# Preparing the first sweep of a graph kernel: row statistics on two engines, degree one-hots on three, degree roots on VectorE

## The chip, the cores and the metric

The program runs on one core of one Trainium2 chip. The time is device microseconds from start to end of the one launch. A profiled execution has its own time, and its trace gives a span, from the first instruction to the last.

## What is computed

The reference takes 50,000 rows x of 64 numbers and 50,000 edges (src, dst, weight, 16 edge numbers), dst sorted. Its first half, where the change lies, is:

```python
def _L0_gnn_ref(emb, edge_attr, edge_index):
    deg = segment_sum(edge_attr, dst, num_segments=N)
    dinv = where(deg > 0, rsqrt(deg), 0.0)
    w = dinv[src] * edge_attr * dinv[dst]
    x = emb
    out = x * alpha                      # alpha = 1 / 4
    for _ in range(3):
        x = segment_sum(x[src] * w[:, None], dst, num_segments=N)
        out = out + x * alpha
    return out

h = maximum(_layernorm(x), 0.0)
x = x + _L0_gnn_ref(h, edge_weight, edge_index)
h = maximum(_layernorm(x), 0.0)
x = x + _L1_gnn_ref(h, edge_index, edge_attr_16, ...)
```

The second half, an attention over each row's edges with a gated update, is not touched.

## The kernel before

The rows of x lie in SBUF as `bigt`, 392 tiles (`NT`) of 128 rows, 66 words apart, and are worked on in place. 784 steps (`STEPS`) of up to 128 edges cover the edges, 7 steps (`B`) make a batch, and there are 112 batches (`NQ`). Eight tiles make a group (`GC`), and there are 49 groups (`NC`). Five instruction streams are written out by hand, one for each engine, and meet at semaphores only. On DVE (VectorE) the helper `link` makes each instruction wait for its own end; instructions without it follow each other freely.

The part up to the first sweep goes like this.

- **Loads.** SP (SyncE) loads dst, weights and src, the small matrices, and then x in 7 chunks of 56 tiles (L387 to L392).
- **Lists.** DVE makes `sel` (L1090, L1091), PE (TensorE) turns the edge lists into steps with it (L828), and DVE makes from that `drel`, which says for each edge slot which row of its tile it goes to, the weights in three bf16 pieces (L1118 to L1126) and the lookup tables `seln` (L1134).
- **Statistics.** `shape_x` makes a bn_stats of each tile, in loops of eight (L1069). Each writes six words per row: count, mean, and count times variance, for two halves of the row. `norm_all` (L1143 to L1156) turns them into `rstd` and `shift`, with one root on ACT (ScalarE, L627).
- **Relu.** When `x_shaped` is given, ACT makes the 392 normed tiles in place (L634).
- **Degrees.** At the same time DVE makes the one-hots of a batch, 128 x 896 bf16, in one tensor_tensor (L1167) into one of four buffers `hotb`, and PE multiplies its seven steps by the weights (L846). `deg_used` counts PE's batches and holds DVE back by four. DVE sums the three pieces (L1172 to L1174), PE turns the result (L851), ACT copies it out of PSUM as `degT` (L637, L639), and PE sums by tile (L856).
- **Roots.** DVE takes the degree from PSUM (L1178, L1179), ACT makes the square root (L641), and DVE makes `dinv`, `dinv2`, `root` and `dlast` (L1182 to L1186).
- **First table.** DVE multiplies each group by `dinv` (L1192) into one of four buffers, and SP stores the group to `t_y[0]` in DRAM (L404).
- **Tables.** DVE makes the tables of offsets and waits that PE, POOL and ACT follow in the sweeps (L1205 to L1255), with two small products on PE between them (L859, L862). `tables` is counted up when they are ready.

Then come three sweeps. POOL (GpSimd) gathers source rows by indirect DMA, 392 in a sweep (L511), DVE makes f32 one-hots (L1374), PE multiplies (L885), and ACT scales and stores the next table (L659, L662). The first gather waits until all of `t_y[0]` is in DRAM. In the first two sweeps DVE also sorts src between the one-hots. POOL has nothing to do between L541, where it spreads a bias over the partitions, and the first gather.

Of the kernel before, what the change touches and what calls it, by code (L numbers as in the profile page):

```python
# [7 lines left out]
I32 = mybir.dt.int32  # L8
U32 = mybir.dt.uint32
# [4 lines left out]
P = 128  # L14
# [23 lines left out]
XC = 7  # L38
PAD_KEY = 60000
# [20 lines left out]
def build(nc, x, src, dst, edge_attr, edge_weight, W_att1, b_att1, W_att2, b_att2, W_lin, b_lin,  # L60
          W_ih, b_ih, W_hh, b_hh, out):
    with ExitStack() as ctx:
# [111 lines left out]
        seln = [scr[0:NQ, k * NT:(k + 1) * NT] for k in range(B)]  # L174
        degT = scr[0:NQ, B * NT:B * NT + B * P]
# [60 lines left out]
        sel_ready, sel_used, row_used = sem("sel_ready"), sem("sel_used"), sem("row_used")  # L236
        row_ready, tops_ready, tops_used = sem("row_ready"), sem("tops_ready"), sem("tops_used")
# [116 lines left out]
        def _(sp):  # L354
# [51 lines left out]
            sp.wait_ge(tables, 2)  # L406
# [102 lines left out]
        def _(pool):  # L509
# [31 lines left out]
            pool.partition_broadcast(bias_n[:, :], nrow[0:1, :]).then_inc(w_done, 1)  # L541
            pool.wait_ge(src_listed, 1)

            for k in range(3):
# [7 lines left out]
                for c in range(NC):  # L552
# [9 lines left out]
                    if c == 3 and k == 0:  # L562
                        pool.wait_ge(tables, 1)
# [45 lines left out]
        def _(act):  # L609
# [15 lines left out]

            act.wait_ge(sq_ask, 1)
# [17 lines left out]
            act.wait_ge(tables, 1)  # L644
# [146 lines left out]
        def _(pe):  # L791
# [32 lines left out]
            for c in range(4):  # L824
                pe.wait_ge(sel_ready, c + 1)
# [4 lines left out]
            mm.then_inc(sel_used, 1)  # L830
# [4 lines left out]
            mm.then_inc(row_used, 1)  # L835
            pe.wait_ge(row_ready, 1)
            for k in range(B):
                mm = T.matmul(ps[7][0:NQ, k:k + 1], nt_row[0:1, k * NQ:(k + 1) * NQ], ones[0:1, 0:1], start=True, stop=True)
            mm.then_inc(row_used, 1)

            pe.wait_ge(row_ready, 2)
            pe.sem_inc(deg_used, 4)
            for q in range(NQ):
                pe.wait_ge(deg_hot, q + 1)
# [23 lines left out]
            pe.wait_ge(tables, 1)  # L868
# [143 lines left out]
        def _(dve):  # L1012
# [76 lines left out]
            for c in range(4):  # L1089
                link(v.tensor_scalar(sel[c], iota_s[0:RT, :], lo_c[:, c:c + 1], None, ALU.is_ge))  # L1090
                v.scalar_tensor_tensor(out=sel[c], in0=iota_s[0:RT, :], scalar=hi_c[:, c:c + 1], in1=sel[c], op0=ALU.is_lt,  # L1091
                                       op1=ALU.mult).then_inc(sel_ready, 1)
# [5 lines left out]

            for c in range(XC - 2):
                shape_x(c)  # L1100
# [16 lines left out]
            dve.wait_ge(sel_used, 1)  # L1117
# [9 lines left out]
            dve.wait_ge(row_used, 1)  # L1127
            link(v.tensor_copy(two(et_row), psum[0:1, 6 * 512:8 * 512].rearrange("p (h w) -> p h w", h=2)[:, :, 0:NT]))
            link(v.tensor_tensor(nt_row, iota_s[0:1, :], et_row, ALU.subtract))
            dve.sem_inc(row_ready, 1)  # L1130
            dve.wait_ge(row_used, 2)
# [4 lines left out]
            dve.sem_inc(row_ready, 1)  # L1136
            for c in range(XC - 2, XC):
                shape_x(c)
            dve.wait_ge(bn, NT)
# [36 lines left out]
            dve.wait_ge(deg_done, 1)  # L1176
            deg = ps[4][:, 0:NT]
            link(v.tensor_scalar(dlast, deg, 0.0, None, ALU.is_gt))  # L1178
            link(v.tensor_scalar(dinv2, deg, TINY, None, ALU.max))  # L1179
            dve.sem_inc(sq_ask, 1)  # L1180
            dve.wait_ge(sq_given, 2)
            link(v.reciprocal(dinv, root))  # L1182
# [4 lines left out]
            for g in range(NC):  # L1187
                m = g % 4
                dve.wait_ge(h_done, GC * (g + 1))
                if g >= 4:  # L1190
                    dve.wait_ge(y_first[m], 16 * (g // 4))
# [481 lines left out]
```

## Time and profile before

| what | value |
|---|---|
| median of 3 runs | 3561.13 us (3560.88 to 3561.18) |
| the profiled execution, its own time | 3560.0 us |
| its span | 3558.2 us |
| busy: PE, PEld, DVE, ACT, POOL | 65%, 58%, 61%, 32%, 66% |
| chain that ended last: POOL, DMA, PE, DVE, ACT | 35%, 13%, 11%, 7%, 2% |
| first gather of the first sweep starts | 345.15 us |

Times inside a trace are microseconds from the start of the span. A busy share is an average over the whole span, and the parts of this kernel have different limits. The chain is followed back from the last instruction, at each step to what released it.

### The profile page before, as it was taken

The page shows a single profiled execution, that of the slowest core. Times are in us where ns is not written, and L with a number is a line of the kernel's source. Part 1 is how long each engine was busy: PE and PEld are TensorE (multiplying, and loading weights), DVE is VectorE, ACT ScalarE, POOL GpSimd, SP SyncE. Part 2 cuts the span into 40 slices and gives each one's busy share as a digit, 9 for nine tenths or more (in the row PEclk, how much of TensorE's full clock was granted, in tenths as well). Part 3 has the DMA queues.
Part 4 walks back from the last instruction along what each step waited for, and adds up shares of the span by engine and source line. Part 5 has one row for each costly group of instructions (what it writes and reads, how often), then busy time and mean ns, then how long its engine had stood idle before and what let it go on. Part 6 is the DMA issues. An engine that isn't in the chain of part 4 may idle for free.

```text
span 3558.2 us, 55082 instructions
## 1 busy us (share of the span) xinstructions
PE 2329.2 (65%) x11346; PEld 2071.7 (58%) x11347; DVE 2175.6 (61%) x7064; ACT 1134.1 (32%) x3773; POOL 2349.8 (66%) x2372
## 2 busy tenths in 40 slices
PE   3031778776787776777784666887666666666664
PEld 1021677776777775666674656776555555555553
DVE  7896755554555553998785222111677777777776
ACT  0292111111111111111113664111555555545553
POOL 0000777776777776777773777775677777777775
PEclk7555555555555555555555555555778777887777
DMA  7004811111111122676446999886111001111110
GB/s 154 0 1 147 87 52 53 50 52 42 53 50 53 52 58 59 180 213 171 136 148 186 261 264 241 204 200 173 25 25 24 24 24 24 25 24 24 24 23 16
DMA packets 457316, 322.22 MB, mean 91 GB/s; under 512 B 320146, under 2 KB 354447, under 8 KB 457139
## 3 DMA queue, kind: packets, MB, share of 16 engines
q1 hardware_dynamic: 243122, 176.17, 18.4%
q0 software_dynamic: 75328, 76.20, 10.0%
q10 hardware_dynamic: 138688, 68.17, 6.7%
q14 instruction: 151, 1.23, 0.1%
q8 instruction: 27, 0.44, 0.1%
HBM read 191.73 MB, written 136.45 MB: 92 GB/s over the span
## 4 chain that ended last, share of the span: by engine, by line
POOL 35%; issue 19%; DMA 13%; PE 11%; DVE 7%; ACT 2%; SPq 1%; POOLq 1%; ACTq 0%; DVEq 0%
POOL space L511 25%; POOL out_dram L515 11%; DMA space<-t_y,srct_i 6%; PE psum L933 6%; DMA space<-t_h 4%; PE psum L885 3%; DVE space L1374 3%; DVE big L1388 1%; DVE big L1387 1%; DVE work L1385 1%; DMA t_dst<-work 1%; DVE work L1384 1%; DMA space<-t_rel 1%; SPq L474 1%; SPq L472 0%
## 5 line engine op out<-in xcount | busy, mean ns | idle before, releaser
L511 POOL DMA_INDIRECT space<-t_y,srct_i x1176 | 1161.5, 988 | 633.2 <-issue 322.4
L885 PE MATMUL psum<-space 128*128 x4704 | 1089.8, 424 | 0.1
L885 PEld LDWEIGHTS psum<-space 128*128 128x128 f32 x4704 | 1028.7, 330 | 15.4 <-issue 0.2
L1374 DVE TENSOR_SCALAR space<-iota_n,drel,space 128x128 f32<-128x128 f32 x2352 | 642.4, 360 | 522.3 <-PE psum L887 512.4
L659 ACT ACTIVATE space<-psum,space 128x64 f32<-128x64 f32 x1176 | 257.4, 330 | 1362.8 <-PE psum L887 1362.7
L511 POOL DMA_INDIRECT big<-t_xr,lst x392 | 389.1, 993 | 177.2 <-issue 133.0
L515 POOL DMA_INDIRECT out_dram<-scr,lst x392 | 411.6, 1050 | 140.8 <-issue 118.3
L511 POOL DMA_INDIRECT space<-t_dst,lst x392 | 380.3, 970 | 119.4 <-issue 119.4
L933 PE MATMUL psum<-space 128*128 x1568 | 363.3, 424 | 0.0
L933 PEld LDWEIGHTS psum<-space 128*128 128x128 f32 x1568 | 342.8, 330 | 4.9
L961 PE MATMUL psum<-rhs,work 128*128 128x144 f32 x784 | 244.6, 409 | 146.6 <-ACT work L746 146.6
L883 PE MATMUL psum<-zeros_b 128*128 128x64 bf16 x336 | 78.0, 232 | 388.8 <-POOLq L566 218.0
L883 PEld LDWEIGHTS psum<-zeros_b 128*128 128x128 bf16 x336 | 35.2, 105 | 458.0 <-issue 457.8
L961 PEld LDWEIGHTS psum<-rhs,work 128*128 128x128 f32 x784 | 194.2, 294 | 160.9 <-issue 134.4
L980 PE MATMUL psum<-rhs_n,space 128*128 128x320 f32 x784 | 230.7, 444 | 30.9 <-ACT space L725 19.1
L1454 DVE TENSOR_SCALAR space<-space,node_of 128x896 f32<-128x896 bf16 x112 | 78.8, 704 | 251.9 <-DMA space<-t_rel 248.0
L1550 DVE TENSOR_TENSOR space<-psum,bias_n 128x320 f32<-128x320 f32 x392 | 190.5, 491 | 68.8 <-PE psum L980 53.5
L962 PE MATMUL psum<-rhs_e,work 113*128 113x144 f32 x784 | 228.7, 387 | 0.0
L980 PEld LDWEIGHTS psum<-rhs_n,space 128*128 128x128 f32 x784 | 144.4, 191 | 102.2 <-ACT space L725 32.6
L962 PEld LDWEIGHTS psum<-rhs_e,work 113*128 113x128 f32 x784 | 191.1, 287 | 0.0
L949 PE MATMUL psum<-ident,space 128*128 128x128 f32 x392 | 71.1, 336 | 171.0 <-DMA space<-t_dst,lst 171.0
L949 PEld LDWEIGHTS psum<-ident,space 128*128 128x128 f32 x392 | 54.4, 170 | 197.4 <-issue 186.0
(373 smaller groups left out, 2896.3 us busy)
## 6 DMA issues: line engine op xcount, KB each, us to landing
t_y<-space ACTq DMA_DIRECT2D x147, 256.0 KB, 2.3
space<-t_h SPq DMA_DIRECT2D x113, 256.0 KB, 2.9
work<-t_y SPq DMA_DIRECT2D x98, 256.0 KB, 2.9
space<-t_rel SPq DMA_DIRECT2D x112, 224.0 KB, 3.9
space<-t_y,srct_i POOLq DMA_INDIRECT x1176, 2.4
t_dst<-space ACTq DMA_DIRECT2D x57, 256.0 KB, 4.3
t_dst<-work ACTq DMA_DIRECT2D x56, 256.0 KB, 4.4
t_y<-space SPq DMA_DIRECT2D x49, 256.0 KB, 2.1
```

Of the source, the lines that this page charges most:

```text
L511: pool.indirect_dma_start(out=dst_ap, out_offset=None, in_=table, in_offset=bass.IndirectOffsetOnAxis(ap=idx, axis=0)).then_inc(s, 16)
L515: pool.indirect_dma_start(out=table, out_offset=bass.IndirectOffsetOnAxis(ap=idx, axis=0), in_=src_ap, in_offset=None, bounds_check=bound, ...
L659: S.activation(Y[m][:, i * D:(i + 1) * D], acc[:, (GC * m + i) * D:(GC * m + i + 1) * D], ACT.Copy, scale=scale[:, bass.ds(c, 1)]).then_in ...
L883: T.matmul(acc[:, bass.ds(off[2 * B], D)], zeros_b, zeros_b[:, 0:D], start=True, stop=False)
L885: T.matmul(acc[:, bass.ds(off[B + i], D)], hotf[m][:, i * P:(i + 1) * P], ring_w[:, bass.ds(off[i], D)], start=False, stop=False)
L933: T.matmul(acc[:, bass.ds(off[i], D)], hotf[m][:, i * P:(i + 1) * P], ring_h[:, bass.ds(off[B + i], D)], start=False, stop=False)
L949: mm = T.transpose(psT[i // 4][:, (i % 4) * P:(i % 4 + 1) * P], G4[k][:, i * WG:i * WG + P], ident[:, :])
L961: T.matmul(o, ftS[h][:, i * P:(i + 1) * P], rhs1[:, :], start=True, stop=False)
L962: T.matmul(o, eaT[h][:, :], rhs_e[:, i * H1:(i + 1) * H1], start=False, stop=True).then_inc(at_h, 1)
L980: T.matmul(banks[i % 3][:, 0:5 * D], ftG[k % 2][:, i * P:(i + 1) * P], rhs_n[:, :], start=True, stop=True).then_inc(gr_m, 1)
L1374: v.tensor_scalar(hotf[m][:, i * P:(i + 1) * P], iota_n[:, :], drel[:, c:c + 1], wst[:, c:c + 1], ALU.is_equal, ALU.mult).then_inc(s.hot, 1)
L1550: v.tensor_tensor(gates[k % 2][:, i, :], banks[i % 3][:, 0:5 * D], bias_n[:, :], ALU.add).then_inc(gr_p, 1)
```

## The change

- ACT makes the statistics of 14 of the 56 tiles of each chunk: for each tile a Copy onto itself with a sum per row, for 14 tiles together two small instructions that write the mean (into both halves' word) and its negative, and then for each tile a Square of the row minus its mean, with a sum per row, into the first half's word. DVE sets the second half's word of these tiles to zero once, and makes bn_stats of the other 42 tiles, written out without a loop.
- Every fourth batch of degree one-hots (q = 3, 7, ... 111) is made by POOL, in seven tensor_scalar of 128 x 128. DVE makes the other three in its old form.
- `degT` is copied out of PSUM by DVE, and the inverse root is made on DVE by a shift, a subtraction from a constant and three steps of Newton's method. ACT has no part in it.
- `dinv` is made first, then the 49 products. `root`, `dinv2` and `dlast` come behind them. The tables that need no degree are moved ahead of `deg_done`; the tables of the later exchange pass are put behind the first four batches of one-hots of the first sweep (`edge_tables`).
- `seln` and `degT` lie in other memory, semaphores are merged and renumbered.

```diff
+XA = 14
+XD = NT // XC - XA
...
+        degT = hotf[0][0:NQ, :]
+        x_junk = edge_s[:, 0:XA * D]
+        x_sum = edge_s[:, XA * D:XA * D + XA]
+        x_neg = edge_s[:, XA * D + XA:XA * D + 2 * XA]
+        newton = hotf[3][:, 0:NT]
...
-            sp.wait_ge(tables, 2)
+            sp.wait_ge(tables, 1)
             sp.dma_start(kx[0:96, :], src[0:96 * 512].rearrange("(p j) -> p j", j=512)).then_inc(ld_key, 16)
...
             pool.partition_broadcast(bias_n[:, :], nrow[0:1, :]).then_inc(w_done, 1)
+            pool.wait_ge(lists_ready, 6)
+            for q in range(3, NQ, 4):
+                pool.wait_ge(deg_used, q + 1)
+                for i in range(B):
+                    pool.tensor_scalar(hotb[3][:, i * P:(i + 1) * P], iota_nb, drel[:, q * B + i:q * B + i + 1], None,
+                                       ALU.is_equal).then_inc(pool_hot, 1)
             pool.wait_ge(src_listed, 1)
...
+            for c in range(XC):
+                act.wait_ge(ld_x[c], 16 + 16 * int(c == XC - 1))
+                own = [(i, c * NT // XC + XD + i) for i in range(XA)]
+                for i, n in own:
+                    S.activation(bigt[:, n, 0:D], bigt[:, n, 0:D], ACT.Copy, accum_out=x_sum[:, i:i + 1]).then_inc(x_stat, 1)
+                act.wait_ge(x_stat, (2 * c + 1) * XA + 2 * c)
+                six = stats[:, own[0][1] * 6:own[0][1] * 6 + XA * 6].rearrange("p (t h w) -> p t h w", h=2, w=3)
+                S.activation(six[:, :, :, 1], x_sum.unsqueeze(2).to_broadcast([P, XA, 2]), ACT.Copy, scale=1.0 / D).then_inc(x_stat, 1)
+                S.activation(x_neg, x_sum, ACT.Copy, scale=-1.0 / D).then_inc(x_stat, 1)
+                act.wait_ge(x_stat, (2 * c + 1) * XA + 2 * c + 2)
+                for i, n in own:
+                    S.activation(x_junk[:, i * D:(i + 1) * D], bigt[:, n, 0:D], ACT.Square, bias=x_neg[:, i:i + 1],
+                                 accum_out=stats[:, 6 * n + 2:6 * n + 3]).then_inc(x_stat, 1)
+
             act.wait_ge(sq_ask, 1)
             S.activation(shift[:, :], rstd[:, :], ACT.Sqrt).then_inc(sq_given, 1)
...
-            act.wait_ge(deg_turned, 1)
-            S.copy(degT[:, 0:512], ps[2][0:NQ, :]).then_inc(deg_copied, 1)
-            act.wait_ge(deg_turned, 2)
-            S.copy(degT[:, 512:B * P], ps[3][0:NQ, 0:B * P - 512]).then_inc(deg_copied, 1)
-            act.wait_ge(sq_ask, 2)
-            S.activation(root, dinv2, ACT.Sqrt).then_inc(sq_given, 1)
...
             for q in range(NQ):
-                pe.wait_ge(deg_hot, q + 1)
+                if q % 4 == 3:
+                    pe.wait_ge(pool_hot, B * (q // 4) + B)
+                else:
+                    pe.wait_ge(deg_hot, 3 * (q // 4) + q % 4 + 1)
...
-            pe.wait_ge(tables, 1)
+            pe.wait_ge(tables, 2)
...
                 dve.wait_ge(ld_x[c], 16 + 16 * int(c == XC - 1))
-                with dve.Fori(c * NT // XC // 8, (c + 1) * NT // XC // 8) as t:
-                    for i in range(8):
-                        n = 8 * t + i
-                        v.bn_stats(stats[:, bass.ds(n * 6, 6)], big[:, bass.ds(n * W2, D)]).then_inc(bn, 1)
+                for n in range(c * NT // XC, c * NT // XC + XD):
+                    v.bn_stats(stats[:, n * 6:n * 6 + 6], bigt[:, n, 0:D]).then_inc(bn, 1)
...
             dve.wait_ge(w_done, 3)
+            dve.wait_ge(x_stat, XC * (2 * XA + 2))
             norm_all(1)
...
             with dve.Fori(0, NQ // 4) as t:
-                for k in range(4):
+                for k in range(3):
                     q = 4 * t + k
                     dve.wait_ge(deg_used, 4 * t + k + 1)
...
+            dve.wait_ge(deg_turned, 1)
+            v.tensor_copy(degT[:, 0:512], ps[2][0:NQ, :]).then_inc(deg_copied, 1)
+            dve.wait_ge(deg_turned, 2)
+            v.tensor_copy(degT[:, 512:B * P], ps[3][0:NQ, 0:B * P - 512]).then_inc(deg_copied, 1)
...
+            link(v.memset(kx[:, :], PAD_KEY))
+            dve.sem_inc(tables, 1)
+            dve.wait_ge(deg_done, 1)
+            deg = ps[4][:, 0:NT]
+            link(v.tensor_scalar(dlast, deg, 0.0, None, ALU.is_gt))
+            link(v.tensor_scalar(dinv2, deg, TINY, None, ALU.max))
+            link(v.tensor_scalar(root.bitcast(U32), dinv2.bitcast(U32), 1, None, ALU.logical_shift_right))
+            link(v.tensor_scalar(root.bitcast(I32), root.bitcast(I32), -1.0, float(0x5F3759DF), ALU.mult, ALU.add))
+            for _ in range(3):
+                link(v.tensor_tensor(newton, root, root, ALU.mult))
+                link(v.scalar_tensor_tensor(out=newton, in0=newton, scalar=-0.5, in1=dinv2, op0=ALU.mult, op1=ALU.mult))
+                link(v.scalar_tensor_tensor(out=root, in0=newton, scalar=1.5, in1=root, op0=ALU.add, op1=ALU.mult))
+            link(v.tensor_tensor(dinv, root, dlast, ALU.mult))
...
+            link(v.scalar_tensor_tensor(out=root, in0=root, scalar=0.25, in1=dinv2, op0=ALU.mult, op1=ALU.mult))
+            link(v.tensor_tensor(dinv2, dinv, dinv, ALU.mult))
+            link(v.tensor_scalar(dlast, dinv, 0.25, None, ALU.mult))
             dve.wait_ge(tops_used, 1)
...
                 hots(b // NQ, b % NQ)
+                if b == 3:
+                    edge_tables()
```

Where the instructions stand now, at the places that the prediction speaks of.

POOL between its last constants and the first gather, before:

```order
L530 IOTA iota_n 128x128
L532 IOTA work 128x512
L533 IOTA limit 128x1
L535 IOTA node_of 128x1
L538 ISA
L538 ISA w2bc<-space 128x144
L539 ISA b2c<-row 128x1
L541 ISA bias_n<-space 128x320
L511 DMA space<-t_y,srct_i 128x64 x32
```

and changed:

```order
L542 IOTA limit 128x1
L544 IOTA node_of 128x1
L547 ISA
L547 ISA w2bc<-space 128x144
L548 ISA b2c<-row 128x1
L550 ISA bias_n<-space 128x320
L555 ISA
L555 TENSOR_SCALAR space<-space,drel 128x128 x196
L520 DMA space<-t_y,srct_i 128x64 x32
```

196 tensor_scalar, in 28 batches of seven, now stand ahead of the first gather.

DVE from the end of the degree one-hots to the first products, before:

```order
L1172 COPY space<-psum 128x784
L1173 TENSOR_TENSOR space<-space,psum 128x784
L1174 TENSOR_TENSOR space<-space,psum 128x784
L1178 TENSOR_SCALAR space<-psum 128x392
L1179 TENSOR_SCALAR space<-psum 128x392
L1182 RECIPROCAL scr<-space 128x392
L1183 TENSOR_TENSOR scr<-scr,space 128x392
L1184 TENSOR_TENSOR space<-scr 128x392
L1185 TENSOR_SCALAR space<-space 128x392
L1186 TENSOR_SCALAR space<-scr 128x392
L1192 TENSOR_TENSOR space<-big,scr 128x512 x49
L1205 CAST tl<-lst 1x784
```

and changed, from the last sum of the three pieces to the copies of the turned degrees (L1219, L1221):

```order
L1199 TENSOR_TENSOR space<-space,psum 128x784
L1210 CAST tl<-lst 1x784
L1211 CAST space<-lst 1x784
L1212 TENSOR_SCALAR scr<-tl 1x112x7
L1213 TENSOR_SCALAR scr<-space 1x112x7
L1214 TENSOR_SCALAR scr<-tl 1x112
L1215 TENSOR_SCALAR scr<-scr 1x112
L1216 TENSOR_SCALAR tl<-space 1x112
L1217 TENSOR_SCALAR scr<-tl 1x112
L1219 COPY space<-psum 112x512
L1221 COPY space<-psum 112x384
L1222 MEMSET tl 1x1
```

Table work that stood behind the 49 products now stands in front of them, and eight instructions of it stand ahead of the copies.

DVE around the 49 products, changed:

```order
L1243 SCALAR_TENSOR_TENSOR space<-space 128x392
L1244 SCALAR_TENSOR_TENSOR space<-space 128x392
L1245 TENSOR_TENSOR scr<-space 128x392
L1251 TENSOR_TENSOR space<-big,scr 128x512 x49
L1255 SCALAR_TENSOR_TENSOR space<-space 128x392
L1256 TENSOR_TENSOR space<-scr 128x392
L1257 TENSOR_SCALAR space<-scr 128x392
L1260 SCALAR_TENSOR_TENSOR lst,count<-psum,limit,ones 128x112 x2
L1264 TENSOR_SCALAR lst<-psum 1x128
L1265 CAST lst<-psum 1x128
L1408 TENSOR_SCALAR space<-iota_n,drel,space 128x128 x7
```

Seven instructions stand between the last product and the first one-hot of the sweep (L1408), where before there were some fifty.

## Rows read from the trace of the kernel before

**Rows 1.** Timeline of POOL, the first gather: start us, us, instruction [idle before <-releaser].
```profile
345.15 1.31 POOL L511 DMA_INDIRECT space<-t_y,srct_i  x1 [239.74 <-DMA t_y<-space]
```
**Rows 2.** Waits of POOL's gathers, 350 to 820 us: us in total, times, longest.
```profile
POOL space L511 <- PE psum L887: 1.2, 4, 0.3
```
**Rows 3.** Timeline of DVE up to the first gather.
```profile
27.41 1.41 DVE L1069 BATCH_NORM_STATS2 work<-big  x6 [1.34 <-DMA big<-in_x_dram]
...
103.27 0.25 DVE L1111 COPY space<-space 1x192 f32<-1x192 f32 x1
...
121.80 0.23 DVE L1135 CAST space<-iota_n 128x128 bf16<-128x128 f32 x1
...
151.97 0.85 DVE L1143 TENSOR_TENSOR space<-work 128x392 f32<-128x392 f32 x1
...
160.49 112.32 DVE L1167 TENSOR_TENSOR space<-space 128x896 bf16<-128x896 bf16 x112 [0.46 <-DVE space L1156]
273.26 0.97 DVE L1172 COPY space<-psum 128x784 f32<-128x784 f32 x1 [0.44 <-PE psum L846]
...
298.90 0.57 DVE L1178 TENSOR_SCALAR space<-psum 128x392 f32<-128x392 f32 x1 [22.66 <-PE psum L856]
...
305.36 2.50 DVE L1192 TENSOR_TENSOR space<-big,scr 128x512 f32<-128x512 f32 x4
...
342.02 0.55 DVE L1205 CAST tl<-lst 1x784 int32<-1x784 f32 x1
...
345.66 0.06 DVE L1213 MEMSET tl<- 1x1 int32 x1
```
**Rows 4.** Timeline of ACT, same columns.
```profile
160.44 129.90 ACT L634 ACTIVATE big<-big,space  x392 [3.64 <-DVEq L1161]
```
**Rows 5.** Groups by line: the degree one-hots: count, busy us, mean ns of one.
```profile
L1167 DVE TENSOR_TENSOR space<-space 128x896 bf16<-128x896 bf16 x112 | 112.3, 1082 | 0.5 <-DVE space L1156 0.5
```
**Rows 6.** Windows: stretch, us, busy PE, PEld, DVE, ACT, POOL, clock, DMA, GB/s.
```profile
68.00:74.00 6.00, 0.00 (x0) 0.00 (x0) 5.10 (x23) 0.00 (x0) 0.00 (x0) 0.50 1.14 222
```
**Rows 7.** Timelines of DVE and ACT elsewhere: the nearest relatives of the new statistics.
```profile
1805.31 1.11 DVE L1406 BATCH_NORM_STATS2 tl<-big 128x6 f32<-128x64 f32 x8
2601.37 0.08 DVE L1487 DVE_READ_ACCUMULATOR space<-psum,w2bc 128x1 f32 x1
2611.48 0.20 ACT L752 ACTIVATE scr<-scr 128x14 f32<-128x14 f32 x1
2611.71 1.78 ACT L755 ACTIVATE scr<-space,scr 128x64 f32<-128x64 f32 x7
```
**Rows 8.** Timeline of PE: one degree batch, the turning, the sums by tile.
```profile
161.64 0.35 PE L846 MATMUL psum<-space 128*128 128x3 bf16 x7 [43.29 <-DVE space L1167]
...
276.35 1.74 PE L851 MATMUL psum<-ident,space 128*112 128x128 f32 x7 [3.13 <-DVEq L1175]
291.23 7.63 PE L856 MATMUL psum<-scr 112*128 112x392 f32 x14 [13.14 <-ACT scr L639]
```
**Rows 9.** Timeline of POOL: a constant that is read and written.
```profile
9.44 0.29 POOL L524 TENSOR_SCALAR_AFFINE_SELECT ident<-ident 128x128 f32<-128x128 f32 x1 [0.17 <-POOL ones L522]
```
**Rows 10.** Timelines of DVE and POOL, 405 to 409 us.
```profile
405.82 0.42 DVE L1285 TENSOR_TENSOR work<-work 128x256 f32<-128x256 f32 x1
406.15 0.42 DVE L1286 TENSOR_TENSOR work<-work 128x256 f32<-128x256 f32 x1
405.74 1.65 POOL L511 DMA_INDIRECT space<-t_y,srct_i  x1 [0.31 <-issue]
407.69 0.95 POOL L511 DMA_INDIRECT space<-t_y,srct_i  x1 [0.30 <-issue]
```
**Rows 11.** Timelines of DVE and POOL, 1470 to 1473 us.
```profile
1470.65 0.69 DVE L1385 TENSOR_TENSOR work<-work,space 128x512 f32<-128x512 f32 x1
1471.38 0.69 DVE L1387 SCALAR_TENSOR_TENSOR big<-big,work 128x512 f32<-128x512 f32 x1
1470.88 1.28 POOL L511 DMA_INDIRECT space<-t_y,srct_i  x1 [0.30 <-issue]
```

More of the change, by code:

```diff
@@ L173, in build @@
         sel = [scr[0:RT, c * STEPS:(c + 1) * STEPS] for c in range(4)]
-        seln = [scr[0:NQ, k * NT:(k + 1) * NT] for k in range(B)]
-        degT = scr[0:NQ, B * NT:B * NT + B * P]
+        seln = [space[0:NQ, 4 * B * P + 4 * GW + k * NT:4 * B * P + 4 * GW + (k + 1) * NT] for k in range(B - 1)]
+        seln.append(hotf[3][0:NQ, NT + P // 2:2 * NT + P // 2])
+        degT = hotf[0][0:NQ, :]
[3 more added lines that the diff above has]
+        newton = hotf[3][:, 0:NT]
         degs = hotf[2][:, 0:STEPS]
@@ L1135, in _ @@
             link(v.tensor_copy(iota_nb, iota_n[:, :]))
[L1136 removed]
+            dve.sem_inc(lists_ready, 1)
             for c in range(XC - 2, XC):
                 shape_x(c)
[L1139 removed]
+            dve.wait_ge(bn, XC * XD)
             def norm(s6, s, d, q, var):
@@ L1175, in _ @@
             dve.sem_inc(deg_summed, 1)
[L1176 to L1182, printed above, removed]
-            link(v.tensor_tensor(dinv, dinv, dlast, ALU.mult))
-            link(v.tensor_tensor(dinv2, dinv, dinv, ALU.mult))
-            link(v.tensor_scalar(root, root, 0.25, None, ALU.mult))
-            link(v.tensor_scalar(dlast, dinv, 0.25, None, ALU.mult))
[L1187 to L1191, printed above, removed]
-                v.tensor_tensor(Y[m][:, :].rearrange("p (i w) -> p i w", w=D),
-                                bigt[:, g * GC:(g + 1) * GC, 0:D],
-                                dinv[:, g * GC:(g + 1) * GC].unsqueeze(2).to_broadcast([P, GC, D]), ALU.mult).then_inc(y_made, 1)
             nt_i, et_i = int_r
@@ L1223, in _ @@
             dve.sem_inc(tops_ready, 1)
+            link(v.memset(kx[:, :], PAD_KEY))
[11 more added lines that the diff above has]
+            link(v.tensor_tensor(dinv, root, dlast, ALU.mult))
+            for g in range(NC):
+                m = g % 4
+                dve.wait_ge(h_done, GC * (g + 1))
+                if g >= 4:
+                    dve.wait_ge(y_first[m], 16 * (g // 4))
+                v.tensor_tensor(Y[m][:, :].rearrange("p (i w) -> p i w", w=D),
+                                bigt[:, g * GC:(g + 1) * GC, 0:D],
+                                dinv[:, g * GC:(g + 1) * GC].unsqueeze(2).to_broadcast([P, GC, D]), ALU.mult).then_inc(y_made, 1)
+            link(v.scalar_tensor_tensor(out=root, in0=root, scalar=0.25, in1=dinv2, op0=ALU.mult, op1=ALU.mult))
+            link(v.tensor_tensor(dinv2, dinv, dinv, ALU.mult))
+            link(v.tensor_scalar(dlast, dinv, 0.25, None, ALU.mult))
             dve.wait_ge(tops_used, 1)
@@ L1256, in _, with edge_tables @@
-            dve.sem_inc(tables, 1)
+            def edge_tables():
+                dve.wait_ge(tops_used, 3)
+                link(v.tensor_copy(rel_s[:, 0:4 * P], ps[5][0:4 * 28, :]))
+                dve.sem_inc(rel_copied, 1)
+                link(v.tensor_copy(rel_s[:, 4 * P:B * P], ps[6][0:4 * 28, 0:3 * P]))
+                dve.sem_inc(rel_copied, 1)
+                link(v.tensor_scalar(last_i, last_i, float(NC - 1), float(GC * P), ALU.min, ALU.mult))
+                link(v.tensor_copy(st_r[:, :, 21], last_i))
+                turn_2 = row_t[0:1, 0:NQ].bitcast(I32)
+                link(v.tensor_copy(last_i, by7(et_row)[:, :, B - 1]))
+                link(v.tensor_scalar(last_i, last_i, 3, None, ALU.logical_shift_right))
+                link(v.tensor_copy(prev_i[:, 1:NQ], last_i[:, 0:NQ - 1]))
+                link(v.tensor_tensor(turn_i, last_i, prev_i, ALU.subtract))
+                for n, t in enumerate((last_i, prev_i)):
+                    link(v.tensor_scalar(same_i, t, 3, 9, ALU.bitwise_and, ALU.logical_shift_left))
+                    link(v.tensor_scalar(same_i, same_i, -float(IDLE), None, ALU.add))
+                    link(v.tensor_tensor(same_i, same_i, turn_i, ALU.mult))
+                    link(v.tensor_scalar(st_r[:, :, 18 + n], same_i, float(IDLE), None, ALU.add))
+                link(v.tensor_scalar(turn_2, turn_i, float(IDLE - NOTHING), float(NOTHING - IDLE), ALU.mult, ALU.add))
+                link(v.tensor_tensor(st_r[:, :, 22], st_r[:, :, 19], turn_2, ALU.add))
+                link(v.tensor_scalar(same_i, prev_i, -float(NC), float(GC * P), ALU.add, ALU.mult))
+                link(v.tensor_tensor(same_i, same_i, turn_i, ALU.mult))
+                link(v.tensor_scalar(st_r[:, :, 20], same_i, float(DUMMY), None, ALU.add))
```

67 lines of the change are left out of this document (24 added, 43 removed).

## The prediction, made before the changed kernel ran

> **What bounds the kernel now.** I began with POOL's timeline and its waits. Its first gather starts at 345.15, after a wait of 239.7 us for the table `t_y[0]` to be in DRAM [rows 1]. Inside the first sweep POOL waits for PE 1.2 us in all; the rest of its idle time is a gap of 0.3 us ahead of each gather [rows 2, 10]. So the sweep runs at POOL's pace, and what moves the first gather moves the end by as much. All of the change lies in front of that gather, so one number is wanted: when the first gather starts.
>
> The timelines of DVE, ACT and PE up to there give the chain. Statistics run from 27.41 to 151.97, with 18.7 us of list work between 103.27 and 121.99, and the norm leads to the first one-hot at 160.49 [rows 3]; Relu on ACT starts beside it [rows 4]. The 112 one-hots take 112.3 us, 1.003 each, without idle; PE needs 0.35 us for a batch [rows 3, 8]. Relu takes 129.9 us, so ACT is free to copy the degrees only at 290.3 [rows 4], although PE had turned them by 278.1 [rows 8]: the reader is to see that ACT costs the chain some 12 us there. The degrees are back at 298.9, the products run from 305.36 to 342.1 (36.7 us, paced by the stores), and the gather follows 3.1 us later [rows 1, 3]. The stages are 160.5 us up to the one-hots, 112.8 to PE's last batch, 32.1 to the first product, 36.7 and 3.1.
>
> **Statistics.** x arrives at 222 GB/s [rows 6]. A chunk of 56 tiles is 1.835 MB, so one lands each 8.27 us, the first at 27.4, where DVE stops waiting for it [rows 3], and the fifth at 60.5. DVE's bn_stats without a loop are eight in 1.11 us, 0.13 each [rows 7], against 0.27 in the loop (280 in the 75.9 us from 27.41 to 103.27). A chunk's 42 take 5.5 us, so DVE waits for x, ends the fifth chunk at 66.0, does its 18.7 us of list work, and has the last 84 at 95.6. That alone would save 56 us. DVE hardly needs ACT's help any more, but it now waits for ACT before the norm. ACT makes for each tile a Copy, a Square with one pointer operand, and two accumulator reads. The nearest ACT row gives 0.24 us a piece (seven in 1.78, overlapping) [rows 7]; a Copy without a pointer I take lower, at 0.17. No ACT accumulator read is in the trace: the lower bound is DVE's 0.08, the upper the smallest ACTIVATE, 0.20 [rows 7]; I take the middle, 0.14. Per chunk that is 14 x (0.17 + 0.24 + 0.28) + 0.7 for the two small instructions and their waits = 10.4 us; seven from 27.4 on end at 100.2. Norm and root take 8.5 us as before. **One-hots and Relu start at 108.7**, 51.8 us earlier. At the lower bound DVE decides and it is 104.1; with Copy and Square both at the pace of Relu in place, 0.33 (392 in 129.9) [rows 4], and 0.20 per read, a chunk is 15.5 us and it is 144.
>
> **One-hots.** If POOL does its seven within the time of DVE's three, four batches take 3.0 us and not 4.0. The nearest row for POOL is the affine_select of the same tile, 0.29 us [rows 9]; I take 0.30, so 2.1 for seven, with ends of 0.20 and 0.50. [...]
>
> What decides is whether POOL gets to read while DVE works. The gather at 405.74 took 1.65 us, its neighbour 0.95 [rows 10]. The surplus of 0.70 is the time from about 0.12 us after its start to 406.57, the end of the second of two DVE instructions that each read two SBUF tensors and that overlap (0.42 long, 0.33 apart). At 1470.88 a gather took 1.28; here the DVE instructions do not overlap, and the surplus of 0.33 runs from the same point to the end of the first only [rows 11]. So POOL's read waits until such an instruction ends, and if the next overlaps it, for that too; DVE is not stretched. L1167 reads `iota_nb` and `drel_b`, both in SBUF, and its instructions are 1.08 us long and 1.003 apart [rows 3, 5]: they overlap. POOL's tensor_scalar reads SBUF as well. Hence POOL stands still while DVE makes its three.
>
> The Trainium skill ("SBUF — State Buffer", section "Who interferes with whom") speaks against the change too: whoever issues first has the shared pair for the whole instruction and the other fully blocks. By that a POOL instruction would also hold up DVE, which no row here shows; it would make a round of four batches up to 0.3 us longer and the end up to 8 us later.
>
> A round then goes: POOL ends batch 4t+3, PE takes it until 0.42 us, POOL starts 4t+7 at 0.54 and gets one instruction in, PE takes 4t+4, DVE starts 4t+8 at 0.85 and is through its three at 3.94. It can't go on, since PE stands before 4t+7. POOL's other six end at 5.74. **A round is 5.74 us** where DVE alone took 4.01. DVE makes nine batches before it first stalls, so the stage is 9.0 + 2.1 + 0.4 + 26 x 5.74 = 160.7 us and not 112.8: 47.9 us lost, its end at 269.4.
>
> **Degrees to `dinv`.** Three sums, 3.0 us, then eight table instructions, 3.6 us (the same ones took 342.02 to 345.66) [rows 3]; the turning, 1.7 us on PE [rows 8], lies beside them. Then two copies on DVE, 1.2, PE's sums by tile, 7.6 [rows 8], with the other table work beside them, and 14 instructions of 128 x 392 at up to 0.57 [rows 3], 8.2 us. With handovers that is 23.8 us and not 32.1, so `dinv` stands at 293.2. Relu ends at 108.7 + 130 = 239: ACT is off the chain. The products take 36.7 and the way to the gather 3.1: **first gather at 333.0**, 12.2 us earlier. The terms: statistics -51.8, one-hots +47.9, degrees -8.3.
>
> **Behind the gather.** Seven short instructions, some 4 us, stand between the last product and the sweep's first one-hot, where some fifty stood. `edge_tables` adds what it took out, about 8 us, behind batch 3. POOL needs PE's first batches only after 32 gathers of 1.25 us, 40 us, and the fifth batch of one-hots then ends some 26 us behind the first gather. SP's key load keeps its place behind the 49 stores. I cost this at nothing; if the cover failed it would be those 8 us.
>
> The profiled execution took 3560.0 us, 1.1 less than the median of the runs shown. 3560.0 - 12.2 is 3547.8, so 3549 as a median. A measurement of this kernel can tell about 0.2%, 7.1 us, from no change.
>
> **The rivals.**
> *POOL reads freely.* A tensor_scalar might fetch in small pieces between DVE's instructions. Then a round is DVE's 3.01, the stage 84.8 us, `dinv` at 217.3, the products end at 254.0, still behind Relu, gather at 257.1: 88 us earlier, 3473. For it speaks that each L1167 has a wait ahead of it that might let POOL in; against it that these waits leave no gap.
> *POOL's price turns the sign.* From 0.38 us per tensor_scalar on, a round is over 6.2 us and the whole gain is gone. At 0.50 it is 3.94 + 6 x 0.50 = 6.9 us, 33 us more in all: 3582, slower. For it: the new instruction takes bf16 and a pointer, which the affine_select does not. Against it: that row moves as many elements, in f32. Accumulator reads at 0.20 work in the same sense and add 12 us.
> *Nothing is left*: a price near 0.35, or slow reads on ACT, and the sum is within 7 us of before.
>
> **How the numbers follow.** My case, one-hots taken in turn and POOL at about 0.3, has 0.45: 3549, with a range of its own from 3530 to 3562; 0.03 of it counts as the same. POOL reading freely has 0.20, slower 0.18, nothing left 0.17. So faster is 0.42 + 0.20 = 0.62, the same 0.20, slower 0.18. To leave out no more than 2 in 10 the range must take in the free case: from 3468, that case with a faster ACT, to 3572.
>
> **What would show it.** The last bn_stats near 95, ACT's last Square near 100; if that is later, my accumulator read is too cheap. POOL's tensor_scalar should have two kinds of lengths, about 0.3 us and, once in a batch, some 3 us that end with DVE's third one-hot. PE's batches should come in rounds of 5.7 us: rounds of 3.0 prove me wrong, rounds over 6.2 turn the sign. The first product at 293, the first gather at 333, and in the sweep the same waits as before; more wait for PE there would show that something behind the gather was late.

## The result, and the profile of the changed kernel

The changed kernel takes 3565.99 us (median of 20 runs, 3558.51 to 3570.28), the kernel before on the same chip 3558.63 (20 runs, 3552.59 to 3563.37). The ratio is 1.002, 95% interval 1.0013 to 1.0027: slower by about 7 us. Forecast was 3549, 12 us faster. The profiled execution took 3566.22 us, its span 3564.4.

POOL's timeline answers to [rows 1]. The columns are as there; the first rows are POOL's new tensor_scalar.

```profile
85.62 4.09 POOL L555 TENSOR_SCALAR space<-space,drel 128x128 bf16<-128x128 bf16 x7 [16.97 <-PEq L864]
108.45 8.20 POOL L555 TENSOR_SCALAR space<-space,drel 128x128 bf16<-128x128 bf16 x7 [18.74 <-PE psum L871]
117.15 6.21 POOL L555 TENSOR_SCALAR space<-space,drel 128x128 bf16<-128x128 bf16 x7 [0.50 <-PE psum L871]
123.86 6.21 POOL L555 TENSOR_SCALAR space<-space,drel 128x128 bf16<-128x128 bf16 x7 [0.50 <-PE psum L871]
...
284.91 4.06 POOL L555 TENSOR_SCALAR space<-space,drel 128x128 bf16<-128x128 bf16 x7 [0.50 <-PE psum L871]
352.96 1.29 POOL L520 DMA_INDIRECT space<-t_y,srct_i  x1 [63.99 <-issue]
```

The first gather starts at 352.96, 7.8 us later than before [rows 1]. A round is the making of four batches, three on DVE and one on POOL. It takes 6.71 us (123.86 - 117.15). POOL is busy in all of it but 0.50 us, so POOL sets the pace. Seven tensor_scalar with nothing beside them take 4.09 us, at the start, and 4.06, at the end: 0.58 apiece, where the sum had 0.30.

The timeline of DVE answers to [rows 3]:

```profile
27.48 5.40 DVE L1092 BATCH_NORM_STATS2 work<-big 128x6 f32<-128x64 f32 x42 [1.04 <-DMA big<-in_x_dram]
...
61.21 5.41 DVE L1092 BATCH_NORM_STATS2 work<-big 128x6 f32<-128x64 f32 x42 [3.59 <-DMA big<-in_x_dram]
66.52 0.23 DVE L1135 COPY space<-space 1x192 f32<-1x192 f32 x1
...
85.41 10.69 DVE L1092 BATCH_NORM_STATS2 work<-big 128x6 f32<-128x64 f32 x84
96.13 0.85 DVE L1167 TENSOR_TENSOR space<-work 128x392 f32<-128x392 f32 x1
...
104.67 9.29 DVE L1192 TENSOR_TENSOR space<-space 128x896 bf16<-128x896 bf16 x9 [0.47 <-DVE space L1180]
117.40 3.19 DVE L1192 TENSOR_TENSOR space<-space 128x896 bf16<-128x896 bf16 x3 [3.44 <-PE psum L871]
...
289.41 0.97 DVE L1197 COPY space<-psum 128x784 f32<-128x784 f32 x1 [7.78 <-PE psum L871]
...
305.21 0.57 DVE L1237 TENSOR_SCALAR space<-psum 128x392 f32<-128x392 f32 x1 [3.79 <-PE psum L881]
...
313.22 2.50 DVE L1251 TENSOR_TENSOR space<-big,scr 128x512 f32<-128x512 f32 x4
```

The norm starts at 96.13, right behind DVE's last bn_stats, with no wait for ACT. One-hots start at 104.67, 55.8 us earlier than before. The stage then ends at 289.4 after 184.7 us, where it took 112.8: 71.9 lost. From there to the first product are 23.8 us instead of 32.1, and from the product to the gather 39.7, as before. So -55.8 + 71.9 - 8.3 = +7.8.

ACT's groups by line for its share of the statistics, which no row of before could price (count, busy us, mean ns):

```profile
L652 ACT ACTIVATE space<-big,space 128x64 f32<-128x64 f32 x98 | 32.6, 333 | 0.2
L645 ACT ACTIVATE big<-big 128x64 f32<-128x64 f32 x98 | 23.4, 240 | 4.4 <-DMA big<-in_x_dram 4.4
L652 ACT ACTIVATION_READ_ACCUMULATOR space<-big,space 128x1 f32 x98 | 18.3, 186 | 0.0
```

PE's timeline, against [rows 8]. Between its groups it waits 5.80 us for POOL; a group of 28 is the four batches that then stand ready:

```profile
116.71 0.91 PE L871 MATMUL psum<-space 128*128 128x3 bf16 x28 [5.44 <-POOL space L555]
123.42 0.91 PE L871 MATMUL psum<-space 128*128 128x3 bf16 x28 [5.80 <-POOL space L555]
```

In the first sweep POOL waits for PE 1.5 us in all, against 1.2 [rows 2]:

```profile
POOL space L520 <- PE psum L912: 1.5, 5, 0.3
```

### One round, instruction by instruction

The first four instructions of POOL and the three of DVE in the round that starts at 117.15, from their timelines:

```profile
117.15 0.60 POOL L555 TENSOR_SCALAR space<-space,drel 128x128 bf16<-128x128 bf16 x1 [0.50 <-PE psum L871]
117.73 2.15 POOL L555 TENSOR_SCALAR space<-space,drel 128x128 bf16<-128x128 bf16 x1
119.86 1.19 POOL L555 TENSOR_SCALAR space<-space,drel 128x128 bf16<-128x128 bf16 x1
121.03 0.59 POOL L555 TENSOR_SCALAR space<-space,drel 128x128 bf16<-128x128 bf16 x1
117.40 1.09 DVE L1192 TENSOR_TENSOR space<-space 128x896 bf16<-128x896 bf16 x1 [3.44 <-PE psum L871]
118.41 1.08 DVE L1192 TENSOR_TENSOR space<-space 128x896 bf16<-128x896 bf16 x1
119.41 1.18 DVE L1192 TENSOR_TENSOR space<-space 128x896 bf16<-128x896 bf16 x1
```

Here "held" means that an instruction of POOL makes no progress while DVE's run. POOL's first is free. Its second is held while DVE's first and second run, to 119.49. There it gets in, although DVE's third has started, and that third is 0.09 us longer than its neighbours: it seems that POOL now holds up DVE a little. POOL's third ends 0.46 us behind DVE's third (120.59). The other four are free. So a round is 7 x 0.577 = 4.04, plus the hold, 1.55 in the second and 0.60 in the third, plus the 0.50 of hand-over: 6.7 us.

### The profile page after: what moved, and what is told of

It reads as the page before. It is cut to its first block, busy times and chain, and to the rows that moved or that the text cites. A ratio compares the mean times of both kernels' runs of the same rounds, so it can differ in the third digit from the quotient of the medians.

```text
span 3564.4 us, 54628 instructions
## 1 busy us (share of the span) xinstructions
PE 2318.5 (65%) x11346; PEld 2071.1 (58%) x11347; DVE 2108.8 (59%) x6951; ACT 1190.5 (33%) x4176; POOL 2526.5 (71%) x2568
## 4 chain that ended last, share of the span: by engine, by line
POOL 38%; issue 20%; DMA 16%; PE 7%; DVE 4%; SPq 3%; ACT 1%; POOLq 1%; ACTq 0%; DVEq 0%
POOL space L520 27%; POOL out_dram L524 11%; DMA space<-t_h 11%; DMA space<-t_y,srct_i 5%; PE psum L910 5%; SPq L483 1%; DVE space L1408 1%; SPq L481 1%; PE psum L958 1%; PE psum L1005 0%; PE psum L908 0%; SPq L485 0%; DVE big L1422 0%; DVE big L1421 0%; DVE work L1419 0%
## 5 line engine op out<-in xcount | busy, mean ns | idle before, releaser
L1408 DVE TENSOR_SCALAR space<-iota_n,drel,space 128x128 f32<-128x128 f32 x2352 | 646.6, 362 | 530.9 <-PE psum L912 522.5
L524 POOL DMA_INDIRECT out_dram<-scr,lst x392 | 420.8, 1073 | 141.1 <-issue 118.2
L555 POOL TENSOR_SCALAR space<-space,drel 128x128 bf16<-128x128 bf16 x196 | 171.6, 892 | 48.8 <-PE psum L871 31.8
```

The source lines that it names most:

```text
L524: pool.indirect_dma_start(out=table, out_offset=bass.IndirectOffsetOnAxis(ap=idx, axis=0), in_=src_ap, in_offset=None, bounds_check=bound, ...
L555: pool.tensor_scalar(hotb[3][:, i * P:(i + 1) * P], iota_nb, drel[:, q * B + i:q * B + i + 1], None, ALU.is_equal).then_inc(pool_hot, 1)
L1408: v.tensor_scalar(hotf[m][:, i * P:(i + 1) * P], iota_n[:, :], drel[:, c:c + 1], wst[:, c:c + 1], ALU.is_equal, ALU.mult).then_inc(s.hot, 1)
```

## The experiments

Ratios are to the kernel before on the same chip in the same hour, which took 3552.7 to 3557.9 us. **Theory:** POOL's tensor_scalar costs 0.58 us of itself, and with DVE's hold that makes POOL the bound; the other terms hold. **Rivals:** the price comes from the type or the pointer; the hold alone is to blame; one of the other terms was also wrong.

### What makes the tensor_scalar dear

Six kinds, six instructions of each (twelve of the last two together), in POOL's idle time ahead of the one-hots; the rest is the change.

```diff
+ probes = ((slot, iota_n, iota_n[:, 5:6], is_equal), (half, zeros_b, iota_n[:, 5:6], is_equal),
+           (slot, iota_n, 5.0, is_equal), (half, zeros_b, 5.0, is_equal),
+           (slot, iota_n, 5.0, add), (half, iota_n, iota_n[:, 5:6], is_equal))
+ for k in range(6): pool.tensor_scalar(dst_t[k], from_t, with_s, None, how)
```

> The changed kernel with 36 more tensor_scalar on POOL in its idle time before 68 us, six of each of six kinds, on unused memory, 128 x 128 each: f32 in and out compared with a pointer; bf16 in and out with a pointer; f32 with a constant; bf16 with a constant; f32 plus a constant; f32 in, bf16 out with a pointer. It asks what the 0.58 us are made of. If bf16 is what makes it dear, the first, third and fifth kind are near the 0.29 us of the affine_select and the second, fourth and sixth at 0.58; if the pointer does it, the first, second and sixth are dear; if it is tensor_scalar itself, all six are near 0.58. The time is that of the changed kernel, 3566 us.

POOL's timeline of that kernel:

```profile
27.84 3.51 POOL L558 TENSOR_SCALAR tl<-iota_n 128x128 f32<-128x128 f32 x6 [9.83 <-issue]
31.44 3.49 POOL L558 TENSOR_SCALAR tl<-zeros_b,iota_n 128x128 bf16<-128x128 bf16 x6
35.02 3.55 POOL L558 TENSOR_SCALAR tl<-iota_n 128x128 f32<-128x128 f32 x6
38.65 3.56 POOL L558 TENSOR_SCALAR tl<-zeros_b 128x128 bf16<-128x128 bf16 x6
42.29 7.17 POOL L558 TENSOR_SCALAR tl<-iota_n 128x128 f32<-128x128 f32 x12
```

The first four kinds take 3.49 to 3.56 us for six instructions, the last two 7.17 for twelve, whatever the type, the scalar (a pointer or a constant) or the operator. The rival of the type and the pointer falls: the same tile in f32 costs 0.58 to 0.61, twice the 0.29 of the affine_select [rows 9]. That affine_select also writes onto its own input, which no tensor_scalar here does; whether this has a part in the difference is open. (This kernel took 3562.48 us in its one run.)

### All one-hots on DVE

```diff
- for q in range(3, NQ, 4): ... pool.tensor_scalar(...)
- for k in range(3):
+ for k in range(4):
```

> The changed kernel with all 112 batches of one-hots made by DVE again, everything else kept. Theory (POOL's batches cost 184.7 us of one-hots where DVE alone needs 112.8, and nothing behind the first gather matters): one-hots start at 104.7 us as in the changed kernel, PE's last batch ends 112.8 later, the first gather starts at 281, 72 us earlier than in the changed kernel, and the time is about 3494 us. Rival (a later stage takes the gain back, or the first sweep is held up by tables and sort steps that now come later against the gathers): first gather at 281 too, but over 3510 us, with more waits of POOL for PE in the sweep.

3490.61 us, ratio 0.9815 (0.9795 to 0.9835). The same kernel again, with the kernel before beside it once more:

> The change with all one-hots on DVE, once more, so that it has five rounds beside the kernel before like the other kernels. Theory and rivals give what the first time gave: ratio 0.981 to 0.983 to the kernel before, first gather at 280.5.

3491.35 us, ratio 0.9813 (0.9800 to 0.9826). POOL's and DVE's timelines of the first:

```profile
105.10 112.30 DVE L1183 TENSOR_TENSOR space<-space 128x896 bf16<-128x896 bf16 x112 [0.47 <-DVE space L1171]
280.50 1.29 POOL L520 DMA_INDIRECT space<-t_y,srct_i  x1 [211.43 <-DMA t_y<-space]
```

The stage is 112.3 us again and the gather 72.5 us earlier than in the change (281.59 in the repeat, 1.1 later than expected). POOL's quarter cost what the rest of the change gained (64.7 us at the gather), and more.

### POOL's quarter alone

The kernel before with only the one-hots divided as in the change.

```diff
+ for q in range(3, NQ, 4): ... pool.tensor_scalar(hotb[3]..., is_equal)
- for k in range(4):
+ for k in range(3):
```

> The kernel before with POOL's quarter of the one-hots alone added. Theory: one-hots start at 160.5, take 184.7 us and end at 345; Relu is long done then, so the 12 us that the degree copies waited for ACT are saved; first product at 365, first gather at 405, about 3618 us. Rival (the loss in the changed kernel belongs to the combination, POOL being held up by the earlier start or by ACT's work): less than 30 us slower than before.

3613.88 us, ratio 1.0161 (1.0141 to 1.0181). The stage is 72.7 us longer (DVE's sums start at 345.97, before at 273.26), the gather 58.6 later, at 403.77. The 14 us between them are mostly ACT's: Relu had ended long before PE was through, so the degree copies waited no more. DVE's and POOL's timelines:

```profile
345.97 0.97 DVE L1181 COPY space<-psum 128x784 f32<-128x784 f32 x1 [7.79 <-PE psum L855]
403.77 1.30 POOL L511 DMA_INDIRECT space<-t_y,srct_i  x1 [58.24 <-issue]
```

### The hold taken away

DVE reads the ramp from PSUM, so its pass has one SBUF operand. POOL is left as it was. The ramp is the row of numbers 0 to 127 that each slot is compared with; in PSUM it is f32, in SBUF bf16.

```diff
+ v.tensor_copy(iota_ps, iota_n)          # once, iota_ps in PSUM
- v.tensor_tensor(hotb[k]..., iota_nb..., drel_b..., is_equal)
+ v.tensor_tensor(hotb[k]..., iota_ps..., drel_b..., is_equal)
```

> The changed kernel with one edit: DVE's one-hots read the row of numbers from PSUM, so that each has one SBUF input. POOL still makes every fourth batch. Theory (price and blocking are two terms: 7 x 0.58 us for POOL plus 2.15 us of blocking in a round of 6.71): the blocking goes, DVE waits for POOL, a round is 0.50 + 4.06 = 4.56 us, the first gather starts near 295 and the time is about 3508 us. Rival (POOL is slow for another reason than DVE's second SBUF input, for instance because any DVE work beside it slows it): rounds stay over 6 us and the time at 3566.

3505.56 us, ratio 0.9851 (0.9831 to 0.9871), gather at 294.90. POOL's timeline:

```profile
113.36 4.06 POOL L556 TENSOR_SCALAR space<-space,drel 128x128 bf16<-128x128 bf16 x7 [0.50 <-PE psum L872]
117.93 4.07 POOL L556 TENSOR_SCALAR space<-space,drel 128x128 bf16<-128x128 bf16 x7 [0.50 <-PE psum L872]
```

The hold is gone and a round is 4.57 us. It was 2.14 of the 6.71. But 4.57 is still more than the 4.01 that DVE needs for four batches alone: this kernel is 15 us slower than the one with all one-hots on DVE. Neither cause alone is to blame, and without the hold POOL's quarter still loses. The edit changes the ramp's type together with its memory. The holds in [rows 10] and [rows 11] stand beside f32 passes with both operands in SBUF, which speaks against f32 as what frees POOL; a bf16 ramp in PSUM was not run.

### Every seventh batch

From the price, POOL pays if its 4.06 + 0.50 us fit beside DVE's batches between two turns. With six of DVE's (6.0 us) they do. By the same estimate five (5.0 us) would do as well; that was not run. The waits are changed to match.

```diff
- for q in range(3, NQ, 4):      # POOL
+ for q in range(6, NQ, 7):
- for k in range(3): q = 4 * t + k ... hotb[k]      # DVE
+ for k in range(6): q = 7 * t + k ... hotb[k % 3]
```

The ramp that DVE reads in PSUM:

> The change with POOL making every seventh batch (from a buffer of its own, DVE cycling through the other three), and with the ramp that DVE reads in PSUM, so that DVE's pass has only one operand in SBUF. Seven tensor_scalar at 0.58 us are 4.1 us, six batches of DVE are 18.5 to 19 us. Theory (POOL pays once its batch is shorter than the time between its turns): a round of seven batches is DVE's six, about 19 to 20 us; four rounds and the rest make the stage about 97 us against 112.8, and 15 us less than with all one-hots on DVE: about 3475 us. Rival (each turn of POOL also stalls PE by a hand-over): a round is 4 us longer, about 3490 us.

3472.47 us, ratio 0.9764 (0.9750 to 0.9778). The rounds came out at 6 us (117.74 - 111.75), sixteen of them; the 19 to 20 us and the four rounds in the expectation were wrong, as they took the 3.1 us of three batches for one. Its stage of 97 us is what came. POOL's and DVE's timelines:

```profile
111.75 4.06 POOL L556 TENSOR_SCALAR space<-space,drel 128x128 bf16<-128x128 bf16 x7 [21.73 <-PE psum L872]
117.74 4.06 POOL L556 TENSOR_SCALAR space<-space,drel 128x128 bf16<-128x128 bf16 x7 [1.93 <-PE psum L872]
263.69 1.29 POOL L521 DMA_INDIRECT space<-t_y,srct_i  x1 [64.05 <-DMA t_y<-space]
104.98 95.89 DVE L1194 TENSOR_TENSOR space<-psum,space 128x896 bf16<-128x896 f32 x96 [0.47 <-DVE space L1182]
```

DVE's 96 batches take 95.89 us without idle; POOL waits 1.93 us a round and is off the path. The gather is 16.8 us earlier than with all on DVE. This is the fastest kernel of the study: 2.4% under the kernel before.

The same with the ramp in SBUF:

> The same, POOL on every seventh batch, but the ramp that DVE reads in SBUF, so that both of DVE's operands lie there as in the change. Theory (POOL gets no operand while DVE's two-operand passes run in a row, so its batch begins only where DVE stops): each round of seven batches loses most of POOL's 4.1 us and the hand-over again, the stage is up to 37 us longer than with the ramp in PSUM: about 3512 us. Rival (POOL gets in between DVE's instructions): no more than a microsecond a round, 3475 to 3480 us.

3519.49 us, ratio 0.9900 (0.9885 to 0.9915), gather at 311.34, 47.7 us behind its twin. The expectation of 37 was too small. POOL's timeline, first a batch of seven, then its second and third instruction together, then its third and fourth:

```profile
124.25 8.65 POOL L555 TENSOR_SCALAR space<-space,drel 128x128 bf16<-128x128 bf16 x7 [0.50 <-PE psum L871]
124.83 4.25 POOL L555 TENSOR_SCALAR space<-space,drel 128x128 bf16<-128x128 bf16 x2
126.96 4.21 POOL L555 TENSOR_SCALAR space<-space,drel 128x128 bf16<-128x128 bf16 x2
```

Beside six DVE passes in a row POOL gets in once in every two: three of its instructions take some 2.1 us each, the other four 0.58. The round is 9.15 us. Where one operand lies (with its type, as above) is worth 1.4%, with the same instructions.

### The statistics

All 56 on DVE, one-hots on DVE:

```diff
- XA = 14
+ XA = 0
```

> The change with all one-hots on DVE, and with all 56 instructions of the first norm's statistics on DVE too, written out one after the other (no share for ACT). The last chunk of x lands at the same time; DVE then still has the statistics that ACT took. Theory (DVE's own count of instructions decides when the norm starts, ACT's partial sums are never waited for): the first one-hot starts at 110.2 instead of 104.7 us, everything behind it keeps its distance, 5.5 us over the kernel with ACT's share: about 3496 us, first gather at 286. Rival (ACT's share is what the norm waits for): no difference, first one-hot at 104.7 and 3491 us.

3490.41 us, ratio 0.9823 (0.9809 to 0.9836). First one-hot at 109.83, gather at 286.13: by the trace, ACT's share is worth 4.7 us at the first one-hot and 4.5 to 5.6 at the gather. The norm and the gather came as the theory had it, but the time is the rival's 3491 and not the expected 3496: the times alone don't tell ACT's share from nothing. DVE's and POOL's timelines:

```profile
109.83 112.32 DVE L1167 TENSOR_TENSOR space<-space 128x896 bf16<-128x896 bf16 x112 [0.47 <-DVE space L1156]
286.13 1.29 POOL L520 DMA_INDIRECT space<-t_y,srct_i  x1 [215.85 <-DMA t_y<-space]
```

The kernel before with the loop written out and nothing else:

```diff
- with dve.Fori(c * NT // XC // 8, (c + 1) * NT // XC // 8) as t: ... bn_stats(...)
+ for n in range(c * NT // XC, (c + 1) * NT // XC):
+     v.bn_stats(stats[:, n * 6:n * 6 + 6], bigt[:, n, 0:D])
```

> The kernel before with nothing changed but the first norm's statistics written out as 56 instructions a chunk instead of a loop of eight. Theory (the loop around the statistics is what made the norm late, at 8 instructions in 1.11 us against 0.13 us for one in a row): the first one-hot starts at 110.2 instead of 160.5 us, everything behind it keeps its distance, about 50 us less: 3507 us against 3557, first gather at 295. Rival (only by sharing the statistics with ACT does the norm start early): first one-hot behind 130 us and 3525 us or more.

3501.54 us, ratio 0.9841 (0.9827 to 0.9854). DVE's timeline:

```profile
27.61 7.16 DVE L1067 BATCH_NORM_STATS2 work<-big 128x6 f32<-128x64 f32 x56 [1.20 <-DMA big<-in_x_dram]
...
87.31 14.22 DVE L1067 BATCH_NORM_STATS2 work<-big 128x6 f32<-128x64 f32 x112
...
110.09 112.31 DVE L1165 TENSOR_TENSOR space<-space 128x896 bf16<-128x896 bf16 x112 [0.47 <-DVE space L1154]
```

It is 0.128 us apiece against 0.27 in the loop. DVE's timeline of the kernel before shows two parts of it, eight instructions 0.23 us apart and then 0.29 us of idle:

```profile
126.74 1.84 DVE L1069 BATCH_NORM_STATS2 work<-big  x8 [0.29 <-issue]
128.87 1.84 DVE L1069 BATCH_NORM_STATS2 work<-big  x8 [0.29 <-issue]
```

So most of the cost lies between the eight and not at the loop's end; in the loop each has its addresses from registers, written out it has them as constants. Whether that is the reason was not tried apart from the loop. The 50.4 us at the first one-hot, nine tenths of the 55.8 that the change won there, come from writing the loop out, and need no ACT.

### The degrees

Copies and root on ACT as before, one-hots on DVE:

```diff
- v.tensor_copy(degT[:, 0:512], ps[2][0:NQ, :])
+ S.copy(degT[:, 0:512], ps[2][0:NQ, :])
- for _ in range(3): ... (Newton's steps on DVE, and the two instructions ahead of them)
+ S.activation(root, dinv2, ACT.Sqrt)
```

The edit also puts `dinv2`, `root` and `dlast` ahead of the products again, as in the kernel before.

> The change with all one-hots on DVE, and with the degree copies and the roots on ACT as in the kernel before. Theory (the 8.3 us that the prediction gave the degrees are real): the last Relu lies behind ACT's copies and its root's table again, the first product starts 8 us later (249.6 instead of 241.3), about 3499 us. Rival (DVE's chain costs what ACT's did): no difference, 3491 us.

3494.14 us, ratio 0.9842 (0.9829 to 0.9855). ACT's timeline:

```profile
104.53 129.90 ACT L657 ACTIVATE big<-big,space  x392 [3.64 <-DVEq L1184]
234.33 0.56 ACT L660 COPY space<-psum 112x512 f32<-112x512 f32 x1
```

The copies wait for Relu; the gather is at 288.49, 8.0 us later than in the first kernel with all one-hots on DVE and 6.9 later than in its repeat. The same edit in the change, with POOL's quarter in place:

> The change as it is, POOL's quarter of the one-hots included, but the degree copies and the root on ACT as in the kernel before. Theory (the degrees on DVE were a gain only against an ACT that still has Relu to do; with POOL's quarter the degree stage ends at 289, long behind Relu's end at 234.5, and an idle ACT does the copies and the root in 18.7 us where DVE's chain takes 23.8): the first product starts some 5 us earlier, at 308, the first gather at 347 to 348 instead of 353.0, and the time is 5 us under the change's: ratio 1.0005 to the kernel before. Rival (the prediction's term as it was written, 8.3 us for the degrees wherever they stand): first gather at 361, 8 us over the change.

3553.14 us, ratio 0.9988 (0.9979 to 0.9997). ACT and DVE:

```profile
294.03 0.58 ACT L666 COPY space<-psum 112x512 f32<-112x512 f32 x1 [59.09 <-PE psum L883]
289.80 0.97 DVE L1204 COPY space<-psum 128x784 f32<-128x784 f32 x1 [7.77 <-PE psum L878]
309.78 2.50 DVE L1254 TENSOR_TENSOR space<-big,scr 128x512 f32<-128x512 f32 x4
```

ACT had been idle for 59 us. From the end of the stage to the first product it is 20.0 us, against 23.8 with DVE's chain: here the move to DVE costs 3.8 us instead of saving 8. (The expectation of 18.7 came from the kernel with POOL's quarter alone, where PE's sums by tile took 6.80 us; here they took 8.08.) The gather is 3.1 us earlier than in the change, but the time is some 11 us less. Where the other 8 come from is open. From the first gather to the end of the span the thirteen profiles read from 3202.2 to 3213.1 us, and the differences lie scattered over the later stages. The two profiles of the kernel with all one-hots on DVE alone read 3203.7 and 3207.9 us.

## Why the prediction was wrong

**What bounds the kernel, and that all lies ahead of the first gather**: right in the main. The gather moved by 7.8 us, the median by 7.4; the waits in the sweep stayed. But what lies behind the gather differs by up to 11 us from kernel to kernel, so that the two numbers agree so closely is partly luck.

**Statistics**, forecast -51.8, measured -55.8. ACT's accumulator read is longer than the sum had it (0.186 us for 0.14), but it lies beside other instructions: a Copy and its read advance ACT by 0.24 us, a Square and its read by 0.33, where the sum had 0.31 and 0.38. ACT's last read ended at 87.0 and not at 100.2, so DVE decided, and the first one-hot came at 104.67, near the 104.1 of the sum's lower bound.

**One-hots**, forecast +47.9, measured +71.9: the step that failed, and its failed term is the price of POOL's instruction. I took 0.30 from the affine_select, the nearest row for the tile but another operation; it is 0.58, above the upper end of 0.50 that I gave. Six times 0.277 is 1.7 us a round, and 43 us over the 26 rounds: with this term alone put right, the sum has the gather some 31 us later than before. The Trainium skill ("GPSIMD Engine Reference", section 3.1) gives 1.8 cycles per element at 1.2 GHz as the best case. For 128 elements that is 0.19 us by estimate; the measured 0.58 is three times as long.

The second term, the hold, had the mechanism right and its length wrong on the other side: I let POOL stand for all three of DVE's passes. [rows 10] showed a hold over two, but DVE had only two in a row there, so that row could not tell what a third does. In the change POOL got in behind the second. That gives back 0.7 us a round, and 5.74 + 1.66 - 0.7 = 6.7. Over 26 rounds it is 18 us: a second miss that made the first look smaller. The Trainium skill ("SBUF — State Buffer", "Who interferes with whom") says that a DVE instruction with two SBUF inputs contends with a GpSimd instruction that reads SBUF. POOL's hold agrees, and so does its full pace once the ramp is in PSUM (4.06 us for seven). The full block of whoever comes second, which the section states for DVE's two-port modes, does not show on DVE here: its pass was 0.09 us longer, not held for a whole instruction of 0.58.

**Degrees**, forecast -8.3, measured -8.3 against the kernel before. The 23.8 us came out part by part. But in the change the move of this work to DVE has no share in the 8.3 us. It saves 7 to 8 us against an ACT that comes late, and where POOL's rounds have pushed the stage beyond Relu's end, ACT does it 3.8 us sooner. The prediction's own numbers had that case, with Relu's end at 239 and the stage's end at 269.4, and it did not ask what an idle ACT would take.

**The rival that decided** was "POOL's price turns the sign": rounds over 6.2 us, as it said. It was not the price alone, though: by that rival's formula 0.58 makes a round of 7.4 us. And its reason, the type and the pointer, is not the cause; what is left is the operation, tensor_scalar against affine_select, with the open point on writing in place.

## What to carry to other kernels

Before giving an engine a share, price one of its instructions by a row of the same operation; the same tile in another operation was wrong by a factor of two. Then give it the share that its price allows, here one in seven and not one in four, and keep one operand of DVE's two-operand passes in PSUM while POOL works. And write out a loop of short instructions before moving a part of them to another engine. A term that moves work off a busy engine has to be priced again once another term has changed when that engine is free.

## What the hardware showed that was not expected

- POOL's tensor_scalar on 128 x 128 advances by 0.58 to 0.61 us in six kinds, and the type does not matter; affine_select on the same tile takes 0.29, in one row.
- While DVE runs `tensor_tensor` passes with both operands in SBUF without a gap, POOL's tensor_scalar gets in once in two passes, 2.1 us for 0.58; with one operand in PSUM it runs at full pace and DVE too (0.999 us a batch).
- An accumulator read on ACT is 0.186 us long but overlaps its neighbours: a Copy of 128 x 64 and its read advance ACT by 0.24 us, a Square and its read by 0.33. What either would take without the read was not measured.
- bn_stats of 128 x 64 on DVE advances by 0.128 us written out, and by 0.27 on average in a loop of eight.
